# A six-layer decoder: cross attention scores over 32 rows, more filler products, and a reordered end of two layers

**Trace summary.** One profiled execution on the slowest core, in us unless ns is written; L12 is line 12 of the kernel. 1 busy time (PEld: TensorE's weight loads), 2 busy tenths in 40 slices (PEclk: granted clock), 3 DMA queues, 4 the chain that ended last, 5 costly groups with the idle time before them and its releaser, 6 DMA issues. The chain is left out here.

```text
span 281.1 us, 4741 instructions; the slowest of 8 cores (277.6 to 281.1 us)
## 1 busy us (share of the span) xinstructions
PE 249.7 (89%) x1676; PEld 173.9 (62%) x1676; DVE 206.7 (74%) x389; ACT 153.7 (55%) x297; POOL 118.6 (42%) x120
## 2 busy tenths in 40 slices
PE   7979999978777788999979999899989979999992
PEld 4665979766543245765766776678856666534461
DVE  0555787768589859756866999999978976556754
ACT  2435656553458357824659895998004663554420
POOL 9022232312358356232413687998723222221431
PEclk9997999999999999999998999999999999999998
DMA  6998100000000000000002806000000000000001
GB/s 158 308 310 300 25 0 3 0 2 0 0 1 2 0 0 1 2 2 2 2 0 27 286 12 263 38 0 3 1 0 0 2 0 2 2 1 0 0 0 37
DMA packets 5894, 12.63 MB, mean 45 GB/s; under 512 B 1744, under 2 KB 3440, under 8 KB 5744
## 3 DMA queue, kind: packets, MB, share of 16 engines
q1 hardware_dynamic: 5728, 12.08, 13.6%
q10 hardware_dynamic: 144, 0.26, 0.3%
HBM read 11.73 MB, written 0.29 MB: 43 GB/s over the span
## 5 line engine op out<-in xcount | busy, mean ns | idle before, releaser
L1559 POOL TENSOR_TENSOR m_state<-m_state,m_c_wide 128x512 f32<-128x512 f32 x30 | 37.2, 1275 | 8.5 <-DMA m_c_wide<-m_c_scratch 6.4
L1888 DVE TENSOR_TENSOR_SCAN m_state<-m_decay,psum 128x1024 f32<-128x1024 f32 x16 | 36.2, 2281 | 1.2
L259 POOL TENSOR_TENSOR probs<-probs,row_inv 128x512 f32<-128x512 f32 x16 | 16.5, 1044 | 47.8 <-DVE row_inv L497 47.8
L1702 PE MATMUL psum<-m_state,w_constants 128*128 128x256 f32 x128 | 30.9, 383 | 0.7 <-DVE m_state L1559 0.4
L66 PE MATMUL psum<-zeros 128*128 128x512 bf16 x99 | 27.0, 397 | 3.1 <-POOL zeros L251 1.3
L101 POOL TENSOR_TENSOR rstd<-var_eps,minus_half 128x1 f32<-128x1 f32 (+1 forms) x18 | 11.0, 610 | 42.1 <-DVE var_eps L94 42.0
L1702 PEld LDWEIGHTS psum<-m_state,w_constants 128*128 128x128 f32 x128 | 23.1, 190 | 5.3 <-POOL m_state L1559 1.5
L1791 ACT ACTIVATE m_decay<-m_delta,m_minus_a 128x254 f32<-128x254 f32 (+1 forms) x56 | 24.7, 524 | 1.3 <-DVE m_state L1888 1.3
L419 ACT ACTIVATE probs<-probs 128x512 f32<-128x512 f32 x16 | 10.1, 630 | 19.8 <-DVE probs L488 19.7
L486 DVE TENSOR_REDUCE row_max<-psum 128x4 f32<-128x512 f32 x16 | 11.1, 691 | 11.7 <-PE psum L298 8.6
L1044 ACT ACTIVATE x_probsT<-psum 77x512 f32<-77x512 f32 x32 | 17.1, 588 | 3.7 <-PE psum L941 3.7
(11 more groups left out here) (280 smaller groups left out, 598.3 us busy)
## 6 DMA issues: line engine op xcount, KB each, us to landing
m_c_wide<-m_c_scratch SPq DMA_DIRECT2D x8, 512.0 KB, 7.4
w_gated<-in_gated SPq DMA_DIRECT2D x1, 1936.0 KB, 20.5
w_mamba<-in_mamba SPq DMA_DIRECT2D x1, 1013.0 KB, 15.1
w_cross<-in_cross SPq DMA_DIRECT2D x1, 519.5 KB, 8.7
w_experts<-in_experts SPq DMA_DIRECT2D x1, 516.0 KB, 13.0
w_queries<-in_queries SPq DMA_DIRECT2D x2, 256.0 KB, 4.4
w_values<-in_values SPq DMA_DIRECT2D x1, 512.0 KB, 6.9
w_a_out<-in_a_out SPq DMA_DIRECT2D x1, 512.0 KB, 9.4
```

The costliest lines, as they stand in the source:

```text
L259: pool.tensor_tensor(probs[:, q % 4, :, :], probs[:, q % 4, :, :], row_inv[:, q % 4, :].unsqueeze(2).broadcast_to([P, 4, P]), ALU.mult).th ...
L1559: engine.tensor_tensor(part, part, rows, ALU.mult).then_inc(done, 1)
L1702: last = pe.matmul(sum_of(h, unit.block), c.w["ident"], columns, start=False, stop=(k > LAST - 2 * TD and half == 1 and i == len(some) - 1 ...
L1888: dve.tensor_tensor_scan(state[:, k % R, :], decay[:, k % R, :], drive_banks(k), 0.0, ALU.mult, ALU.add).then_inc(scanned, 1)
```

**Old kernel.**

- median of 3 runs: 283.79 us (282.77 to 296.09)
- profiled execution: 282.9 us; span of its slowest core 281.1 us
- spans of the eight cores: 277.6 to 281.1 us
- granted TensorE clock, means of the cores: 0.983 to 0.998
- PE (TensorE) busy: 249.7 us, 89%
- DVE (VectorE) busy: 206.7 us, 74%
- ACT (ScalarE) busy: 153.7 us, 55%
- POOL (GpSimd) busy: 118.6 us, 42%

**Task.**

```python
def _L1_xattn_ref(values, keys, queries, mask, Wv, Wk, Wq, Wo, bo):
    ...
    energy = jnp.einsum('nqhd,nkhd->nhqk', q, k)
    energy = jnp.where(mask == 0, jnp.float32(-1e+20), energy)
    attn = jax.nn.softmax(energy / SCALE, axis=3)
    out = jnp.einsum('nhqk,nkhd->nqhd', attn, v).reshape(n, -1, H * D)
    return out @ Wo.T + bo

def step(h, inp):            # state space layer
    dA_t, dBu_t, c_t = inp
    h = dA_t * h + dBu_t
    y = jnp.einsum('bdn,bn->bd', h, c_t)
    return (h, y)

for e in range(E):           # gated experts, the last sublayer
    mask = (idx == e).astype(x.dtype)
    h = silu(jnp.einsum('tkd,hd->tkh', xs, w1[e]) + b1[e])
    x2 = jnp.einsum('tkh,dh->tkd', h, w2[e]) + b2[e]
    x3 = jnp.einsum('tkd,hd->tkh', xs, w3[e]) + b3[e]
    y = y + jnp.sum(x2 * x3 * mask[:, :, None], axis=1)
z = silu(xt @ sw1.T) * (xt @ sw2.T) @ sw3.T
```

**Modification.** Scores of both cross attentions take only the 32 rows that hold the keys of their four heads, the mask product as well, and the two mask products of a half are issued ahead of its two score products. Fillers are added: 3 at the head, 6, 2 and 2 at the start of the first cross attention, 3 and 4 at the end of the state space layer, and 2 after each score half of the second cross attention's first three steps. The last scan is split in two; GpSimd reads its first half, VectorE the second. In the last layer GpSimd adds up seven products instead of six, the last expert's outer product goes to another bank and ahead of the shared sums, and the final sums run half by half.

```diff
--- before.py
+++ after.py
@@ -338,7 +338,7 @@
             last.then_inc(outT_used, 1)
 
         pe.wait_ge(c.cleared, ZEROS)
-        keep_warm(c, pe, outT_bank, 7)
+        keep_warm(c, pe, outT_bank, 10)
         for ch in range(3):
             project(0, ch)
         for s in range(S + 2):
@@ -628,9 +628,13 @@
             pe.wait_ge(self.keys_ready, 16 * XH)
             pe.wait_ge(c.prepared, KEY_BIAS)
         for q in groups_of(half):
-            out = score_banks(c)[:, q, :, :]
-            pe.matmul(out, c.ident16[:, :], c.key_bias[:, j, :].unsqueeze(1).broadcast_to([P, HC, SC]), start=True, stop=False)
-            last = pe.matmul(out, c.xT[:, j * P:(j + 1) * P], c.keys[:, j, q * HC:(q + 1) * HC, :], start=False, stop=True)
+            rows = rows_of(q)
+            pe.matmul(score_banks(c)[:, q, :, :], c.ident16[rows, rows.start:rows.start + 1].broadcast_to([HC * XD, P]),
+                      c.key_bias[rows, j, :].unsqueeze(1).broadcast_to([HC * XD, HC, SC]), start=True, stop=False)
+        for q in groups_of(half):
+            rows = rows_of(q)
+            last = pe.matmul(score_banks(c)[:, q, :, :], c.xT[rows, j * P:(j + 1) * P], c.keys[rows, j, q * HC:(q + 1) * HC, :],
+                             start=False, stop=True)
         last.then_inc(self.scores_done, 1)
 
     def on_sync(self, sp):
@@ -668,6 +672,11 @@
 def groups_of(half):
 
     return range(half * NC // 2, (half + 1) * NC // 2)
+
+
+def rows_of(q):
+
+    return slice(q * HC * XD, (q + 1) * HC * XD)
 
 
 def half_of(half):
@@ -743,8 +752,8 @@
         if half == 0 and j >= 2:
             pe.wait_ge(self.shifted, 2 * j - 1)
         for q in range(NC // 2):
-            h = half * XH // 2 + q * HC
-            last = pe.matmul(self.score_banks(j, half)[:, q, :, :], self.qT[:, j * P:(j + 1) * P], c.keys[:, j, h:h + HC, :],
+            h, rows = half * XH // 2 + q * HC, rows_of(half * NC // 2 + q)
+            last = pe.matmul(self.score_banks(j, half)[:, q, :, :], self.qT[rows, j * P:(j + 1) * P], c.keys[rows, j, h:h + HC, :],
                              start=True, stop=True)
         last.then_inc(self.scores_done, 1)
 
@@ -977,9 +986,12 @@
                 pe.matmul(last_y, heads_outT[:, j % 2, :], w["wo"], start=False, stop=True).then_inc(out_done, 1)
 
         if tempered:
+            keep_warm(c, pe, bank(6), 6)
             first.turn(pe, B - 1)
+            keep_warm(c, pe, bank(6), 2)
             first.scores(pe, B - 2, 1)
             first.query(pe, B - 1)
+            keep_warm(c, pe, bank(6), 2)
             for half in range(2):
                 first.scores(pe, B - 1, half)
 
@@ -997,6 +1009,8 @@
             for half in range(2):
                 if not tempered and i < B:
                     scores(i, half)
+                    if i < B - 1:
+                        keep_warm(c, pe, c.y_bank, 2)
                 if half == 0 and i >= 3:
                     project_out(i - 3)
                 if half == 1 and 2 <= i <= B + 1:
@@ -1549,10 +1563,10 @@
 
         return bank((6, 7, 2, 3)[j])[:, 0:P]
 
-    def read_unit(engine, k, done):
+    def read_unit(engine, k, done, halves=range(2)):
 
         unit = UNITS[k]
-        for half in range(2):
+        for half in halves:
             some = unit.half_states(half)
             part = state[:, k % R, half * W:(half + 1) * W].rearrange("p (i c) -> p i c", i=2)
             rows = c_wide[:, :, some[0], :] if unit.pair is None else c_wide[:, unit.pair, some[0]:some[-1] + 1, :]
@@ -1607,6 +1621,9 @@
                 unit = UNITS[k]
                 pool.wait_ge(c_loaded[unit.states[0] // 4], 16 if unit.pair == 0 else 32)
             read_unit(pool, k, read_done)
+        pool.wait_ge(scanned, U)
+        pool.wait_ge(c_loaded[3], 32)
+        read_unit(pool, LAST, read_done, halves=range(1))
         for j in range(0, B, 2):
             invert_deviation(c, pool, j, count=2)
 
@@ -1690,10 +1707,10 @@
         def sum_states(k):
             unit = UNITS[k]
             for half in range(2):
-                if k < LAST:
+                if k < LAST or half == 0:
                     pe.wait_ge(read_done, 2 * k + half + 1)
                 else:
-                    pe.wait_ge(last_read_done, half + 1)
+                    pe.wait_ge(last_read_done, 1)
                 some = unit.half_states(half)
                 part = state[:, k % R, half * W:(half + 1) * W].rearrange("p (i c) -> p i c", i=len(some))
                 for h in range(PAIRS) if unit.pair is None else (unit.pair,):
@@ -1714,7 +1731,7 @@
             if h == 0:
                 pe.wait_ge(gate_done, TD)
             else:
-                pe.wait_ge(scanned, U)
+                pe.wait_ge(scanned, U + 1)
             for j in sequences:
                 pe.matmul(y_of(j), c.w["ident"], c.x_all[:, j, :], start=True, stop=False)
             for t in range(TD):
@@ -1763,8 +1780,10 @@
             pe.wait_ge(c.normed, c.n0 + j + 1)
             last = pe.transpose(sum_bank[0][:, j * P:(j + 1) * P], c.x_all[:, j, :], c.w["ident"])
         last.then_inc(c.turned, 1)
+        keep_warm(c, pe, c.y_bank, 3)
         pe.wait_ge(c.xT_ready, 2 * c.turns + 1)
         context.scores(pe, 0, 0)
+        keep_warm(c, pe, c.y_bank, 4)
         for j in range(B // 2, B):
             pe.wait_ge(c.normed, c.n0 + j + 1)
             last = pe.transpose(sum_bank[1][:, j * P:(j + 1) * P], c.x_all[:, j, :], c.w["ident"])
@@ -1885,8 +1904,9 @@
                 dve.wait_ge(drive_done, sum(not unit.by_token for unit in UNITS[:k + 1]))
             if k >= R:
                 dve.wait_ge(summed, k - R + 1)
-            dve.tensor_tensor_scan(state[:, k % R, :], decay[:, k % R, :], drive_banks(k), 0.0,
-                                   ALU.mult, ALU.add).then_inc(scanned, 1)
+            for some in (slice(0, 2 * W),) if k < LAST else (slice(0, W), slice(W, 2 * W)):
+                dve.tensor_tensor_scan(state[:, k % R, some], decay[:, k % R, some], drive_banks(k)[:, some], 0.0,
+                                       ALU.mult, ALU.add).then_inc(scanned, 1)
 
         def gated(h):
             dve.wait_ge(summed, U - TD + TD * h)
@@ -1913,9 +1933,9 @@
             if k == LAST:
                 gated(0)
             scan_unit(k)
-        dve.wait_ge(scanned, U)
+        dve.wait_ge(scanned, U + 1)
         dve.wait_ge(c_loaded[3], 32)
-        read_unit(dve, LAST, last_read_done)
+        read_unit(dve, LAST, last_read_done, halves=range(1, 2))
         statistics(0)
         gated(1)
         for j in range(B // 2):
@@ -1958,12 +1978,12 @@
     y_done, y_stored = sem("f_y_done"), sem("f_y_stored")
     shared_done = sem("f_shared_done")
 
-    SUMMED = E - 2
+    SUMMED = E - 1
 
     turned_bank = bank(0)
 
-    out_bank = [bank(0)] * (E - 1) + [bank(1)]
     w_bank, h_bank, gate_bank = [bank(1), bank(2)], [bank(3), bank(6)], [bank(4), bank(5)]
+    out_bank = [bank(0)] * (E - 1) + [h_bank[1]]
 
     HALVES = [range(B // 2), range(B // 2, B)]
     half_bank = [c.y_bank, h_bank[0]]
@@ -2043,8 +2063,6 @@
             pe.wait_ge(hidden_done, NSH + e + 1)
             if 1 <= e < E - 1:
                 pe.wait_ge(product_done, e)
-            elif e == E - 1:
-                pe.wait_ge(masked, E - 1)
             pe.matmul(out_bank[e][:, :], c.w["f_w2"][:, e, :], hidden[:, e % 2, :], start=True, stop=True).then_inc(out_done, 1)
 
         def start_y(half):
@@ -2060,20 +2078,14 @@
             for j in HALVES[half]:
                 pe.matmul(y_of(j), shared_product[:, s, j * P:(j + 1) * P], c.w["f_sw3"][:, s, :], start=False, stop=False)
 
-        def accumulate_experts():
-
-            for e in range(SUMMED - 1, E):
-                if e < SUMMED:
-                    pe.wait_ge(added, SUMMED - 1)
-                    source = expert_sum[:, e % 2, :]
-                else:
-                    pe.wait_ge(product_done, e + 1)
-                    source = product[:, e % 2, :]
-                for j in range(B):
-                    last = pe.matmul(y_of(j), source[:, j * P:(j + 1) * P], c.w["ident"], start=False,
-                                     stop=(e == E - 1 and j + 1 in (B // 2, B)))
-                    if e == E - 1:
-                        last.then_inc(y_done, 1)
+        def accumulate_experts(half):
+            pe.wait_ge(product_done, E)
+            for j in HALVES[half]:
+                pe.matmul(y_of(j), product[:, (E - 1) % 2, j * P:(j + 1) * P], c.w["ident"], start=False, stop=False)
+            pe.wait_ge(added, SUMMED - 1)
+            for j in HALVES[half]:
+                pe.matmul(y_of(j), expert_sum[:, (SUMMED - 1) % 2, j * P:(j + 1) * P], c.w["ident"], start=False,
+                          stop=(j == HALVES[half][-1])).then_inc(y_done, 1)
 
         weights_there(c, pe, "gated")
         pe.wait_ge(c.xT_ready, 2 * c.turns)
@@ -2090,11 +2102,12 @@
             outer(e - 1)
             if e in (2, 3):
                 accumulate_shared(e - 2, 0)
+        outer(E - 1)
```

(4 more changed lines are left out.)

**Outcome.** Run time went up by 3.8%.

The changed kernel took 295.93 us (median of 6, 293.94 to 299.25), beside 285.77 us for the kernel before (median of 6, 282.77 to 298.33); the ratio is 1.038, with a 95% interval of 1.025 to 1.051. In every one of the six executions two or four cores ran at a mean granted TensorE clock of 0.87 to 0.90, so the ratio sets such executions of the changed kernel beside undisturbed ones of the kernel before.

What follows compares the result with a forecast made beforehand. It took TensorE to bound the second cross attention, with VectorE nearly as busy. Gains of 1.8 + 0.5 + 0.45 + 0.3, about 3.0 us, from 283.4 gave 280.4 us, between 278.4 and 282.8.

Steps and rivals of the forecast that it cites:

- three more fillers at the head: Start of the kernel: they delay the first projections into a wait for weights, so nearly nothing is lost.
- Its rival, products on 32 rows that do not overlap: Second cross attention: without overlap each filler pair adds 2 to 3 us in all, giving 285.5 us; no chance of its own.
- Products on 32 rows overlap: Second cross attention's scores: groups on different 32 rows run together, so a half falls from about 1.3 to about 0.65 us.
- What is left of it in the second cross attention: Six halves give 3.9 us, five filler pairs at 0.43 us take 2.15, about 1.8 us is left.
- The prediction's own bound: Second cross attention: VectorE's idle time, about 2 us in the full stretch, allows the gain of about 1.8 us.
- State space layer's end: Last unit's read: with one half on GpSimd instead of both on VectorE, the sums end 0.5 us earlier.
- The seven fillers of that stretch: State space layer's end: the fillers fall in waits for copies and norms.
- The very end: Last layer: earlier expert product and fewer remaining products shrink VectorE's 1.41 us wait before the statistics; about 0.45 us earlier.
- First cross attention: Faster scores give perhaps 0.3 us, as VectorE is full behind them; its fillers fill waits.

**Why the prediction was wrong.**

The prediction was 280.4 us (278.4 to 282.8), with a chance of 0.03 for slower by over 2%. It counted from 283.4 us, which is none of the measured times (the median was 283.79 us, the profiled execution 282.9). The change took 295.93 us, 3.8% more than the kernel before.

**The main cause, and the step that failed.** The prediction said that three more fillers at the head delay the first projections into a wait for weights, "so nearly nothing is lost". The delay is as it said; that nothing is lost by it is what failed. With three more fillers, on pairs of cores the granted clock fell to 0.81 between 10 and 14 us and stayed there for some 150 us. Such cores spanned 292.9 us (median of 18 in six executions), those at full clock 276.95 us (median of 30). Ten fillers instead of seven, put alone into the kernel before, took it from 282.47 to 298.75 us, and all six executions had cores at the low clock. With seven, all else of the change kept, 282.55 us were measured, with cores at the low clock in two of six executions, beside four of fifteen in the kernel before. With ten and a forced pause before the third projection, 283.29 us, and no core of ten executions lost the clock. So that the three fillers cost the clock is shown. That they do it by closing waits of TensorE near the start is less firmly so: the forced pause speaks for it, and so do the traces, pair by pair (below), but a pause of that length also lets the clock drop to half for a while, and the two weren't told apart. The prediction priced fillers as time on one core's TensorE, and the clock as given. The times of the kernel before held a warning, 296.09 beside 282.77 us: a few percent of time lost in some executions, and the change touched what sets it off. Its rival, products on 32 rows that do not overlap, wasn't what made the time.

This bears on what the Trainium skill says in "TensorE: Matmul & The Clock Gate", section "Seeing it yourself": a peak-current limit takes the clock to 13/16, 81.2%, once a third core of a die runs dense products, and holds it while the load lasts. The 0.81 measured here agrees. The Trainium skill lets the limit take a whole die; here it took pairs, (0, 1), (2, 3), (4, 5) or (6, 7), in three of the changed kernel's six executions a single pair, with both cores of the pair each time, and the measurement decides. It was also gone on core 1 from 168 us on (0.99) although TensorE was 94% busy there. The same section of the Trainium skill has zeroed inputs run unthrottled. No run here tests that: the fillers of zeros at the head ran by themselves, at half rate (0.43 us each, where a later pair takes 0.43 us), and the clock fell behind them, while projections and scores with real data ran.

**Products on 32 rows overlap: right.** A half of the scores takes 0.78 us from start to start, where it took 1.31 before. Forecast were 0.65 us; the size was 0.13 us short, and what makes those 0.13 us wasn't looked into. The Trainium skill, in "TensorE: Matmul & The Clock Gate", section "Part 3: Packing small matmuls — row/col tiling", has products on distinct groups of rows run concurrently; the trace agrees, at 1.7 times for two groups.

**What is left of it in the second cross attention: mis-sized, 1.8 us forecast, 0.18 us measured** (27.17 to 26.99 us, cores at full clock). A pair of fillers was priced at 0.43 us and measured at 0.52 (from one half to the next 1.30 us with a pair between, less 0.78), so a half and its pair last as long as the half did before. And one pair, overlooked, stands between the arrival of the transposed rows and the first scores in the loop, where before the scores went at once. Without the pairs the stage took 25.50 us, so even then the faster scores gave 1.7 us and not the 3.9 forecast for them: TensorE then waits 1.6 us in the loop for ScalarE and VectorE. The prediction's own bound, about 2 us of idle time on VectorE, was near that.

**State space layer's end: right, 0.5 us forecast, 0.45 measured** (6.56 to 6.11 us from the last scan to the transposes). GpSimd's half is read while VectorE still scans. Two scans of half the columns took 2.32 us where one took 2.28, and VectorE's read fell from 1.29 to 0.74 us. The seven fillers of that stretch cost nothing, as forecast: from the first two transposes to the next two it took 2.60 us in both kernels.

**The very end: right in direction, by another way than the one named, 0.45 us forecast, 1.05 measured** (37.65 to 36.60 us from the router to the last norm). VectorE's wait before the statistics didn't shrink, it was 1.41 us and is 1.50; what went is an idle microsecond ahead of it. With the last expert's outer product earlier, its multiplication follows the one before it at once, where it used to start 1.04 us after that ended (core 0 before, where the row stands by itself, and core 4 after, where both make one row):

```profile
271.17 0.75 DVE L2159 SCALAR_TENSOR_TENSOR f_product<-psum,w_gated,f_gate 128x512 f32<-128x512 f32 x1 [1.04 <-issue]
267.84 1.40 DVE L2172 SCALAR_TENSOR_TENSOR f_product<-psum,w_gated,f_gate 128x512 f32<-128x512 f32 x2
```

**First cross attention: about right, 0.3 us forecast, 0.4 measured** (19.68 to 19.28 us from the second row maximum to the query sums). The gain is 0.5 us at one place, where VectorE has nothing to do until a score half is there (core 1 before, core 4 after):

```profile
74.28 0.80 DVE L755 TENSOR_REDUCE x_row_max<-psum 128x8 f32<-128x616 f32 x1 [2.27 <-PE psum L747]
74.25 0.80 DVE L764 TENSOR_REDUCE x_row_max<-psum 128x8 f32<-128x616 f32 x1 [1.76 <-PE psum L756]
```

Behind it 0.1 us is lost again (11.43 to 11.53 us from the fourth row maximum to the query sums), so the fillers don't only fill waits: they hold up the product of the last queries, and ScalarE's copy of it starts at 81.26 us, against 80.98 before, on cores that reach that maximum at the same time (76.91 and 76.94 us).

In all, a core at full clock went from 279.3 us (median) to 276.95: 2.35 us of the 3.0 forecast. The steps named add up to 2.1 us; the rest, about 0.3, wasn't pinned down. The gain is real and was hidden behind 16 us of lost clock on other cores.

**What to carry to other kernels.**

A filler costs more than its own time: ask what idle time it closes, on all cores at once, and what full-rate work then follows without a stop; a wait near the start may be what keeps the clock. When a kernel's times already fall into two groups some per cent apart, look at the granted clock of every core first, and price a change by its chance of moving executions from one group to the other. After fast parts are made faster, fillers have to be priced again: here six pairs gave back 1.5 us of 1.7.

**What the runs showed of the hardware that was not expected.**

- The granted clock fell to 0.81 between 10 and 14 us and stayed there for about 150 us. Three fillers of zeros, 0.43 us each, moved it from 4 executions in 15 to 6 in 6. In one execution of the kernel before, which took 314.64 us, two cores had 0.81 as the mean of their whole span.
- The cores lose it in pairs, and a core's own idle time doesn't decide. In the changed kernel core 4 had no idle time from 2 to 10 us and kept the clock with core 5, which had 1.08 us, while core 1 had none and lost it with core 0, which had 0.90. In the kernel before with ten fillers core 7 idled 0.82 us and lost it with core 6, which idled 0.09.
- Added up over both cores of a pair, the idle time sorts them. In the traces of six kernels (the two compared, ten fillers alone, seven fillers with and without the filler pairs of the second cross attention, ten with a forced pause) the four pairs that lost the clock had idled 0.00, 0.90, 0.91 and 1.08 us together from 2 to 10 us, and of the twenty that kept it one had 1.08 us and all others 1.74 or more. That is read from one execution of each kernel and not shown by a change of its own. In the kernels with seven fillers most first projections also ran at half rate (1.98 to 2.05 us), so what exactly trips it stays open.
- A filler pair of 0.43 us between score products of 32 rows cost 0.52 us.
